# A sixth slot for the ring of expert weights, ten end buffers for the output projection, and 4 KB of descriptor scratch for GpSimd

## The chip, the cores and the metric

The kernel runs on all 8 cores of one Trainium2 chip, one program with other data on each core. A core has TensorE (PE, matmuls into PSUM), VectorE (DVE), ScalarE (ACT), GpSimd (POOL) and SyncE (SP), and 16 DMA engines that all queues of the core share. The metric is the device time of the slowest core in microseconds.

## The reference

A layer norm is followed by causal attention (16 heads of 128, rotary positions and RMS norm on q and k) and by a mixture of 32 experts of which each token takes 4. Both results are added to the input. Cut to what matters:

```python
xn = _layernorm(x, axis=-1)                      # x: 4 x 2048 x 2048
x = x + attention(xn, W_qkv, W_o) + ffn(xn, gate, gate_up_proj, down_proj)

# ffn
gate_up = jnp.einsum('TD,EDF->TEF', x, gate_up_proj)        # 32 experts, 2048 -> 2 x 768
g, u = jnp.split(gate_up, 2, axis=-1)
next_states = jnp.einsum('TEF,EFD->TED', u * jax.nn.silu(g), down_proj)
next_states = (next_states * router_weights[..., None]).sum(axis=1)   # top 4, normalized
```

## The kernel before

Each core owns 1024 tokens of one sequence (8 tiles of 128) and keeps all 2048 of it, normalized and transposed, in xnT for the attention. Everything is written out by hand: each engine has one program (run_tensor, run_vector, run_scalar, run_gpsimd, run_sync), all walk the same list SCHED, and semaphores tie them together.

The stages are these. In the start 16 tiles of x are loaded by SP into xstage, normalized into xn_tmp, transposed by PE into xnT, and the router's tables are made (tabS: which tokens a block gathers; widx: which weights). In the middle the expert steps and the attention steps are interleaved. An expert has two blocks of 128 tokens, m = 2e and x = 2e + 1. Steps of a block are TX (transpose of the 128 gathered rows in xg), GU 0 to 3 (gate and up, a quarter each), HT (transpose of the hidden values) and DN 0 and 1 (down). The output projection (steps W, four column groups og by eight token tiles tb) comes after all of them.

The expert weights are 6 pieces for each expert, 192 in all. A piece is 3 MB of float32 in HBM and is cast by the DMA to 1.5 MB of bf16 in one of NR = 5 slots of the ring. Piece n lies in slot n % NR. Block m reads it first; then GpSimd issues an indirect load of the same slot (load_other, line 1186), which moves nothing where both blocks use the same expert. When block x has read it as well, GpSimd issues the load of piece n + NR (load_piece, line 1181). In the start GpSimd loads the first NR pieces as soon as the memory that xn_tmp and xstage share with the ring is free.

All of GpSimd's DMAs go through one queue in the order of its program: ring pieces, gathers of tokens (line 1195), scatters of expert results to y_scr (line 1203), attention weights into the four wring buffers (line 1192), and the 16 pieces of the output projection's weights (load_wo, line 1210). Their descriptors are written into a scratch at the low end of SBUF, 16 KB of each partition by default, which is why the tensors begin at SB_BASE = 16512.

The tail: SP stores ao_scr (line 1299), then waits for one of the last ring pieces and for all of these stores, and loads attn_out (4 MB) and resid (8 MB, the original x, line 1307), which takes the memory of xnT. PE runs the W steps on attn_out and the wo pieces; DVE adds each PSUM tile to resid (line 1092), which needs resid landed; SP loads the sixteen y4b tiles, 2 MB each, into three buffers (line 1319), DVE sums each into resid with the router's weights (line 1102), and ACT issues the stores of out. The 16 wo pieces are numbered j = 4 og + c // 4. Before, they cycle through 11 buffers: wring 0 to 3 for j % 11 < 4, and wend 0 to 6, which lie in the ring's memory from RING + 32768 on:

```python
    def wo_buffer(j):
        if j % 11 < 4:
            return wring[j % 11], w_in[j % 11], w_count(48 + j % 11 + 4 * (j // 11))
        return wend[j % 11 - 4], we_in[j % 11 - 4], 16 * (j // 11 + 1)
```

The first four are loaded when the last head's projections release wring. Seven follow behind the last scatter, four when the first column group is done, and the last one when the second is.

Of the kernel before, what the change touches and what calls it, by code (L numbers as in the profile page):

```python
# [7 lines left out]
BF16 = mybir.dt.bfloat16  # L8
# [6 lines left out]
P = 128  # L15
# [9 lines left out]
NT = TOWN // P  # L25
# [4 lines left out]
NR = 5  # L30
# [9 lines left out]
SB_BASE = 16512  # L40
# [124 lines left out]
def build_nc():  # L165
    nc = bass.Bass("TRN2", target_bir_lowering=False)
# [16 lines left out]
    def at(name, shape, dtype, off):  # L183
# [34 lines left out]
    wend = [at(f"wend{i}", [P, 2048], BF16, RING + 32768 + i * 4096) for i in range(7)]  # L218
    xstage = [at(f"xstage{i}", [P, D], F32, off) for i, off in enumerate(
        (M0 + 8192, M0, AT + 25600, AT, RING + 36864, RING + 45056, RING + 53248))]  # L220
    xn_tmp = [at(f"xn_tmp{i}", [P, D], BF16, off) for i, off in enumerate(
        (M0 + 16384, M0 + 20480, WR + 8192, WR + 12288, RING + 24576, RING + 28672, RING + 32768))]
# [99 lines left out]
    we_in = [sem(f"we_in{i}") for i in range(7)]  # L322
# [43 lines left out]
    def w_count(w):  # L366
        return 16 * (w // NW + 1)
# [3 lines left out]
    def wo_buffer(j):  # L371
        if j % 11 < 4:
            return wring[j % 11], w_in[j % 11], w_count(48 + j % 11 + 4 * (j // 11))
        return wend[j % 11 - 4], we_in[j % 11 - 4], 16 * (j // 11 + 1)
# [845 lines left out]
    def run_gpsimd(gpsimd):  # L1220
# [9 lines left out]
        load_piece(gpsimd, 1)  # L1230

# [4 lines left out]
        load_piece(gpsimd, 2)  # L1236
        gpsimd.wait_ge(ln_out, 12)
        load_piece(gpsimd, 3)
# [7 lines left out]
        load_piece(gpsimd, 4)  # L1246
# [6 lines left out]
        for kind, u, v in SCHED[LEAD:]:  # L1253
            if late is not None and kind not in ("TX", "HT"):
                scatter_y(gpsimd, late[0], late[1])
                if late == (NB - 1, 1):

                    for j in range(4, 11):
                        load_wo(gpsimd, j)
                late = None  # L1260
            if kind in ("V", "Q", "W"):
# [5 lines left out]
                if kind == "W" and v == NT - 1 and u < 2:  # L1267
                    a_filled(gpsimd, kind, u, v)
                    for j in range(4 * u + 11, min(4 * u + 15, 16)):
                        load_wo(gpsimd, j)  # L1270
# [5 lines left out]
            elif kind in ("GU", "DN"):  # L1276
                piece = NPC * (u // 2) + (v if kind == "GU" else 4 + v)
                bank, n = MU[("GU", u, v) if kind == "GU" else ("DN", u, 2 * v + 1)]
                gpsimd.wait_ge(m_full[bank], n + 1)
                if u % 2 == 0:  # L1280
                    load_other(gpsimd, piece)
                elif piece + NR < NE * NPC:
                    load_piece(gpsimd, piece + NR)
                if kind == "DN":
                    late = (u, v)
# [145 lines left out]
```

## Time and profile before

| what | us |
|---|---|
| median of 3 runs | 2511.45 |
| lowest and highest run | 2508.58, 2512.48 |
| profiled execution, first to last instruction, slowest core (core 0) | 2493.4 |
| the same, fastest core (core 6) | 2451.2 |
| PE busy on core 0 | 2093.6 |
| GpSimd busy on core 0 | 543.6 |
| DVE, ACT busy on core 0 | 940.8, 992.8 |

The span of the profiled execution is 18.05 us below the median of the runs; start and end of the program lie around it. Busy time is what an engine spent in its instructions. The time of a DMA is told in two ways: from its issue to its landing, which includes what stands before it in its queue, and as the share of the 16 DMA engines' time that packets take in a window. GB/s are bytes as they are written, so a load that is cast from float32 to bf16 reads twice as many.

### The profile page before, as it was taken

The numbers are of one execution on the slowest core, as the hardware profiler recorded it, in microseconds if no ns is written. First come the engines' busy times: TensorE is split into PE (matmuls) and PEld (weight loads), VectorE is DVE, ScalarE is ACT, GpSimd is POOL, SyncE is SP. The second block draws the span as 40 slices with busy tenths as digits, with TensorE's granted clock in tenths as the row PEclk, the third lists the DMA queues.
The fourth block names the chain that finished last, engine by engine and source line by source line (L and its number), as shares of the span: only waits on it lengthen the run. The fifth ranks groups of instructions, "written<-read, shape, count | busy, mean of one in ns | idle before, by whom it ended". The sixth has DMA issues, their size and how long they took to land.

```text
span 2493.4 us, 39760 instructions; the slowest of 8 cores (2451.2 to 2493.4 us)
## 1 busy us (share of the span) xinstructions
PE 2093.6 (84%) x12721; PEld 1203.9 (48%) x12899; DVE 940.8 (38%) x2005; ACT 992.8 (40%) x1967; POOL 543.6 (22%) x645
## 2 busy tenths in 40 slices
PE   3479789988898989888898989897988899887691
PEld 3345445644464547444654456444644464443240
DVE  6723342344324432434242423342243324342177
ACT  5833444354425442445344433443353424452000
POOL 0022222222222222222222222222122222222000
PEclk9689999999999999999999999999999999998796
DMA  9989999999999999999999999999989999999999
GB/s 281 197 151 179 172 176 174 178 174 178 178 182 170 180 171 182 167 181 175 183 160 179 179 184 174 165 179 184 177 163 184 169 179 177 183 177 228 266 263 336
DMA packets 109847, 469.78 MB, mean 188 GB/s; under 512 B 49872, under 2 KB 54096, under 8 KB 79952
## 3 DMA queue, kind: packets, MB, share of 16 engines
q0 software_dynamic: 92304, 386.20, 88.0%
q1 hardware_dynamic: 12608, 67.15, 8.4%
q10 hardware_dynamic: 4736, 13.88, 1.4%
q8 instruction: 113, 1.85, 0.3%
q14 instruction: 86, 0.70, 0.1%
HBM read 1373.13 MB, written 83.89 MB: 584 GB/s over the span
## 4 chain that ended last, share of the span: by engine, by line
PE 58%; DMA 23%; DVE 6%; ACT 4%; issue 4%; DVEq 2%; another core or an unknown queue 2%; ACTq 1%; SPq 0%; POOLq 0%
PE PM L556 20%; DMA ring<-wall 17%; PE PA L478 11%; PE PM L578 11%; PE PA L446 8%; DMA y4b<-y_scr 3%; DMA xstage<-x_tiles 2%; DVE resid L1102 2%; PE PM L535 1%; PE PA L511 1%; PE PA L496 1%; PE PA L498 1%; PE PA L524 1%; ACT sl L689 1%
## 5 line engine op out<-in xcount | busy, mean ns | idle before, releaser
L556 PE MATMUL PM<-ring,xT 128*128 128x384 bf16 x4096 | 723.9, 332 | 63.7 <-DMA ring<-wall 51.4
L556 PEld LDWEIGHTS PM<-ring,xT 128*128 128x128 bf16 x4096 | 401.9, 99 | 341.3 <-issue 87.0
L578 PE MATMUL PM<-ring,hT 128*128 128x512 bf16 x1466 | 381.8, 412 | 75.7 <-DVE hT L1164 31.3
L1186 POOL DMA_INDIRECT ring<-wall,widx x192 | 196.5, 1023 | 777.0 <-PE PM L556 414.4
L478 PE MATMUL PA<-xnT,wring 128*128 128x512 bf16 x1506 | 343.8, 379 | 2.1 <-ACT q_sb L658 0.3
L687 ACT ACTIVATE sl<-gs 128x192 f32<-128x192 f32 x256 | 92.9, 363 | 584.5 <-DVE gs L1068 584.5
L578 PEld LDWEIGHTS PM<-ring,hT 128*128 128x128 bf16 x1536 | 156.2, 104 | 264.2 <-issue 126.8
L1068 DVE TENSOR_SCALAR gs<-PM 128x192 f32<-128x192 f32 x256 | 91.2, 356 | 431.7 <-PE PM L556 430.2
L1075 DVE TENSOR_TENSOR gs<-gs,sl 128x192 f32<-128x192 f32 x256 | 91.6, 358 | 419.2 <-ACT sl L691 419.2
L1181 POOL DMA_DIRECT2D ring<-wall x190 | 107.3, 565 | 624.0 <-PE PM L578 292.9
L446 PE MATMUL PA<-wring,xnT 128*128 128x256 bf16 x2048 | 237.7, 275 | 4.1 <-DMA wring<-watt 4.1
L478 PEld LDWEIGHTS PA<-xnT,wring 128*128 128x128 bf16 x1536 | 150.3, 98 | 178.2 <-issue 1.5
L446 PEld LDWEIGHTS PA<-wring,xnT 128*128 128x128 bf16 x2048 | 201.7, 99 | 37.2 <-issue 5.1
L669 ACT ACTIVATE attnT<-PA 128x512 bf16<-128x512 f32 (+3 forms) x384 | 165.2, 481 | 116.4 <-PE PA L511 116.2
L1085 DVE COPY yb<-PM 128x512 f32<-128x512 f32 x128 | 88.4, 690 | 282.6 <-PE PM L578 279.8
L496 PE MATMUL PA<-attnT,vbuf 128*128 128x512 bf16 (+3 forms) x360 | 113.3, 328 | 44.9 <-DVE attnT L1054 30.2
L1203 POOL DMA_INDIRECT y_scr<-yb,tabS x128 | 135.1, 1055 | 73.0 <-issue 50.3
L498 PE MATMUL PA<-attnT,onesb2d 128*128 128x512 bf16 (+2 forms) x383 | 122.3, 332 | 5.4 <-ACT attnT L669 2.5
L698 ACT COPY yb<-PM 128x512 f32<-128x512 f32 x128 | 75.0, 586 | 123.3 <-PE PM L578 123.1
L689 ACT ACTIVATE sl<-sl,fconst_sb 128x192 f32<-128x192 f32 x256 | 116.3, 454 | 18.5 <-issue 1.0
L1021 DVE TENSOR_TENSOR qa<-q_sb,rope_sb 128x512 f32<-128x512 bf16 x96 | 66.4, 692 | 123.2 <-ACT q_sb L658 123.2
L511 PE MATMUL PA<-qf,kf 128*128 128x512 bf16 (+3 forms) x375 | 94.4, 332 | 15.6 <-DVE kf L1037 14.7
(145 smaller groups left out, 1933.3 us busy)
## 6 DMA issues: line engine op xcount, KB each, us to landing
ring<-wall POOLq DMA_DIRECT2D x190, 1536.0 KB, 19.8
y4b<-y_scr SPq DMA_DIRECT2D x16, 2048.0 KB, 18.4
wring<-watt POOLq DMA_DIRECT2D x56, 512.0 KB, 12.9
xstage<-x_tiles SPq DMA_DIRECT2D x16, 1024.0 KB, 26.2
resid<-x_tiles SPq DMA_DIRECT2D x1, 8192.0 KB, 56.8
out<-resid ACTq DMA_DIRECT2D x16, 512.0 KB, 18.8
xn_scr<-xn_tmp ACTq DMA_DIRECT2D x8, 512.0 KB, 21.5
ao_scr<-atst SPq DMA_DIRECT2D x32, 128.0 KB, 12.2
```

What stands on the lines that cost most here:

```text
L446: mm = tensor.matmul(out=PA[bank][:, s * 256:(s + 1) * 256], lhsT=xcols(k, (2 * tt + s) * P, P), rhs=wring[(w0 + k // 8) % NW][:, (k % 8) ...
L478: mm = tensor.matmul(out=PA[bank][:], lhsT=wring[w % NW][:, k * HD:(k + 1) * HD], rhs=xcols(k, tg * 512, 512), start=(k == 0), stop=(k == ...
L496: tensor.matmul(out=PA[ab][:, c0:512], lhsT=vbuf[:, kt * 256 + (h % 2) * P: kt * 256 + (h % 2 + 1) * P], rhs=attnT[t % 4][:, c0:512], star ...
L498: tensor.matmul(out=PA[db][:, c0:512], lhsT=onesb2d[:], rhs=attnT[t % 4][:, c0:512], start=first, stop=last, skip_group_check=True).then_i ...
L511: tensor.matmul(out=PA[bank][:, c0:512], lhsT=kf[:, kt * P:(kt + 1) * P], rhs=qf[:, g * 512 + c0:(g + 1) * 512], start=True, stop=True, sk ...
L556: mm = tensor.matmul(out=PM[bank][:, 0:384], lhsT=xT[b % 2][:, k * P:(k + 1) * P], rhs=buf[:, k * 384:(k + 1) * 384], start=(k == 0), stop ...
L578: mm = tensor.matmul(out=PM[bank][:], lhsT=hT[:, j * P:(j + 1) * P], rhs=buf[:, j * 1024 + c * 512: j * 1024 + (c + 1) * 512], start=(j == ...
L669: scalar.activation(out=attnT[t % 4][:, c0:512], in_=PA[bank][:, c0:512], func=AF.Exp).then_inc(a_free[bank], 1)
L689: scalar.activation(out=s[:], in_=s[:], func=AF.Ln, bias=fconst[:, 4:5])
L1181: gpsimd.dma_start(out=ring[n % NR][:], in_=wall_d[n * P:(n + 1) * P, :]).then_inc(r_in[n % NR], 16)
L1186: gpsimd.indirect_dma_start(out=ring[n % NR][:], out_offset=None, in_=wall_d[:], in_offset=bass.IndirectOffsetOnAxis(ap=widx[:, i * 33 + e ...
L1203: gpsimd.indirect_dma_start(out=y4_d[i][:], out_offset=bass.IndirectOffsetOnAxis(ap=tabS[:, NB + b:NB + b + 1], axis=0), in_=yb[i][:], in_ ...
```

## The change

The scratch is made 4096 bytes, SB_BASE follows it down to 4224, and of the 12288 bytes that come free in each partition a sixth ring slot is made (NR = 6). What shares memory with the ring is placed anew: xn_tmp 4 to 6 and xstage 4 to 6 move up by 12288 bytes, so slots 0, 1 and 2 are free from the start. GpSimd loads three pieces instead of two behind the first wait and one in each of the same places as before after that.

The longer ring also holds ten wend buffers instead of seven. Each wo piece 4 to 13 gets one of its own; 14 and 15 take wring 0 and 1. Pieces 4 to 7 are now loaded when PE has done GU 3 of the last block (their memory is that of the ring slots already read), 8 to 13 behind the last scatter, and 14 and 15 when the first column group is done.

```diff
-NR = 5
+NR = 6
...
-SB_BASE = 16512
+SCRATCH = 4096
+SB_BASE = SCRATCH + 128
...
-    nc = bass.Bass("TRN2", target_bir_lowering=False)
+    nc = bass.Bass("TRN2", target_bir_lowering=False, dynamic_dma_scratch_size=SCRATCH)
...
-    wend = [at(f"wend{i}", [P, 2048], BF16, RING + 32768 + i * 4096) for i in range(7)]
+    wend = [at(f"wend{i}", [P, 2048], BF16, RING + 32768 + i * 4096) for i in range(10)]
...
-        (M0 + 8192, M0, AT + 25600, AT, RING + 36864, RING + 45056, RING + 53248))]
+        (M0 + 8192, M0, AT + 25600, AT, RING + 49152, RING + 57344, RING + 65536))]
...
-        (M0 + 16384, M0 + 20480, WR + 8192, WR + 12288, RING + 24576, RING + 28672, RING + 32768))]
+        (M0 + 16384, M0 + 20480, WR + 8192, WR + 12288, RING + 36864, RING + 40960, RING + 45056))]
...
-        if j % 11 < 4:
-            return wring[j % 11], w_in[j % 11], w_count(48 + j % 11 + 4 * (j // 11))
-        return wend[j % 11 - 4], we_in[j % 11 - 4], 16 * (j // 11 + 1)
+        if j % 14 < 4:
+            return wring[j % 14], w_in[j % 14], w_count(48 + j % 14 + 4 * (j // 14))
+        return wend[j - 4], we_in[j - 4], 16
...
         load_piece(gpsimd, 0)
         load_piece(gpsimd, 1)
+        load_piece(gpsimd, 2)
...
-        load_piece(gpsimd, 2)
+        load_piece(gpsimd, 3)
         gpsimd.wait_ge(ln_out, 12)
-        load_piece(gpsimd, 3)
+        load_piece(gpsimd, 4)
...
-        load_piece(gpsimd, 4)
+        load_piece(gpsimd, 5)
...
                 if late == (NB - 1, 1):
 
-                    for j in range(4, 11):
+                    for j in range(8, 14):
                         load_wo(gpsimd, j)
...
-                if kind == "W" and v == NT - 1 and u < 2:
+                if kind == "W" and v == NT - 1 and u == 0:
                     a_filled(gpsimd, kind, u, v)
-                    for j in range(4 * u + 11, min(4 * u + 15, 16)):
+                    for j in range(14, 16):
                         load_wo(gpsimd, j)
...
+                if (kind, u, v) == ("GU", NB - 1, 3):
+                    for j in range(4, 8):
+                        load_wo(gpsimd, j)
```

GpSimd's queue in the start, before. ring_45 to ring_49 are slots 0 to 4, wring_50 to 53 the attention weights, xg the gathers:

```order
L1181 DMA ring_45<-wall 128x6144 [waits x_in6]
L1181 DMA ring_46<-wall 128x6144
L1181 DMA ring_47<-wall 128x6144 [waits m_full1,xs_st4,xs_st5,xs_st6]
L1181 DMA ring_48<-wall 128x6144 [waits ln_out]
L1195 DMA xg<-xn_scr,tabS 128x2048 [waits xs_st0,xs_st1,xs_st2,xs_st3,xs_st4,xs_st5,xs_st6,m_full3,rt_tab]
L1181 DMA ring_49<-wall 128x6144 [waits ln_out]
L1192 DMA wring_52<-watt 128x2048 [waits m_full2,m_full3]
L1192 DMA wring_53<-watt 128x2048
L1195 DMA xg<-xn_scr,tabS 128x2048 [waits m_full1]
```

The same stretch after; ring_45 to ring_50 are now slots 0 to 5, and the numbers of wring are one higher:

```order
L1182 DMA ring_45<-wall 128x6144 [waits x_in6]
L1182 DMA ring_46<-wall 128x6144
L1182 DMA ring_47<-wall 128x6144
L1182 DMA ring_48<-wall 128x6144 [waits m_full1,xs_st4,xs_st5,xs_st6]
L1182 DMA ring_49<-wall 128x6144 [waits ln_out]
L1196 DMA xg<-xn_scr,tabS 128x2048 [waits xs_st0,xs_st1,xs_st2,xs_st3,xs_st4,xs_st5,xs_st6,m_full3,rt_tab]
L1182 DMA ring_50<-wall 128x6144 [waits ln_out]
L1193 DMA wring_53<-watt 128x2048 [waits m_full2,m_full3]
L1193 DMA wring_54<-watt 128x2048
L1196 DMA xg<-xn_scr,tabS 128x2048 [waits m_full1]
```

Four loads stand ahead of the wait for ln_out instead of three, and the first gather has five loads in front of it instead of four.

GpSimd's queue at the end, before. y_scr are the scatters, the wend loads behind them are the wo pieces 4 to 10, and the wring loads 11 and on:

```order
L1203 DMA y_scr<-yb_74,tabS 4096x1024 [waits m_full2,m_full1,m_free0,m_free1]
L1203 DMA y_scr<-yb_75,tabS 4096x1024 [waits m_full3,m_free2,m_free3]
L1210 DMA wend_87<-watt 128x2048
L1210 DMA wend_88<-watt 128x2048
L1210 DMA wend_89<-watt 128x2048
L1210 DMA wend_90<-watt 128x2048
L1210 DMA wend_91<-watt 128x2048
L1210 DMA wend_92<-watt 128x2048
L1210 DMA wend_93<-watt 128x2048
L1210 DMA wring_50<-watt 128x2048 [waits a_full3]
L1210 DMA wring_51<-watt 128x2048
L1210 DMA wring_52<-watt 128x2048
```

The same end after; wend_88 to wend_97 are the ten buffers:

```order
L1211 DMA wend_88<-watt 128x2048 [waits m_full2]
L1211 DMA wend_89<-watt 128x2048
L1211 DMA wend_90<-watt 128x2048
L1211 DMA wend_91<-watt 128x2048
L1204 DMA y_scr<-yb_75,tabS 4096x1024 [waits m_full1,m_free0,m_free1]
L1204 DMA y_scr<-yb_76,tabS 4096x1024 [waits m_full3,m_free2,m_free3]
L1211 DMA wend_92<-watt 128x2048
L1211 DMA wend_93<-watt 128x2048
L1211 DMA wend_94<-watt 128x2048
L1211 DMA wend_95<-watt 128x2048
L1211 DMA wend_96<-watt 128x2048
L1211 DMA wend_97<-watt 128x2048
```

Four of the loads have moved ahead of the last two scatters, and six stand behind them. In both programs the list goes on after a wait for a_full3: before with wring_53 and wend_87, after with wring_51 and wring_52.

## Rows read from the trace of the kernel before

**Rows 1.** the page: busy times, and the share of DMA time in 40 slices

```profile
PE 2093.6 (84%) x12721; PEld 1203.9 (48%) x12899; DVE 940.8 (38%) x2005; ACT 992.8 (40%) x1967; POOL 543.6 (22%) x645
...
DMA  9989999999999999999999999999989999999999
```

**Rows 2.** windows: us, busy us (instructions) per engine, PEclk, DMA share, GB/s

```profile
180.00:2240.00 2060.00, 1841.10 (x11207) 1062.11 (x11368) 724.72 (x1625) 870.19 (x1780) 503.46 (x589) 0.97 0.99 176
```

**Rows 3.** waits of PE, 160 to 2240 us: total us, times, longest

```profile
PE PM L556 <- DMA ring<-wall: 50.9, 27, 3.5
...
PE PM L578 <- DMA ring<-wall: 26.6, 8, 4.9
```

**Rows 4.** windows of 3.6 us in the middle, columns as in rows 2

```profile
1289.40:1293.00 3.60, 3.55 (x18) 1.60 (x17) 1.92 (x4) 1.99 (x3) 1.35 (x2) 1.00 0.23 24
```

**Rows 5.** timeline of GpSimd: start, us, instruction [idle before, releaser]

```profile
1291.09 0.55 POOL L1181 DMA_DIRECT2D ring<-wall  x1 [10.73 <-PE PM L578]
```

**Rows 6.** timeline of DVE and PE when resid has landed

```profile
2338.57 3.02 DVE L1092 TENSOR_TENSOR resid<-resid,PA 128x512 f32<-128x512 f32 x4 [39.88 <-DMA resid<-x_tiles]
...
2339.40 1.86 PE L524 MATMUL PA<-wring,attn_out 128*128 128x512 bf16 x4 [23.51 <-DVE resid L1092]
```

**Rows 7.** waits from 2370 us to the end

```profile
DVE resid L1102 <- DMA y4b<-y_scr: 17.2, 12, 3.8
```

**Rows 8.** timeline of GpSimd in the start

```profile
72.64 1.63 POOL L1181 DMA_DIRECT2D ring<-wall  x3 [35.19 <-DMA xstage<-x_tiles]
84.43 0.53 POOL L1181 DMA_DIRECT2D ring<-wall  x1 [10.16 <-ACT xn_tmp L731]
...
118.56 0.56 POOL L1181 DMA_DIRECT2D ring<-wall  x1
```

**Rows 9.** line 1181, the plain ring loads: ns min/median/max, first and last; landing us

```profile
L1181 POOL DMA_DIRECT2D ring<-wall x190: 527/567/603, 72.6 to 2245.0; - x190
...
DMA to landing us min/median/max: 10.8/19.8/36.2
```

**Rows 10.** windows in the start, columns as in rows 2

```profile
110.00:121.00 11.00, 4.95 (x48) 4.57 (x48) 4.84 (x14) 9.28 (x12) 1.61 (x2) 0.66 0.51 90
...
143.00:157.00 14.00, 13.27 (x83) 8.00 (x84) 3.98 (x11) 4.57 (x11) 3.87 (x5) 0.88 0.39 72
```

**Rows 11.** timeline of PE at the second gather

```profile
143.03 1.32 PE L535 MATMUL PM<-identb,xg 128*128 128x128 bf16 x16 [3.36 <-DMA xg<-xn_scr,tabS]
```

**Rows 12.** transposes of line 535: idle before them; gathers of line 1195: landing

```profile
  DMA xg<-xn_scr,tabS: 3.4, 1
...
DMA to landing us min/median/max: 4.8/16.7/24.8
```

**Rows 13.** timeline of GpSimd at the end

```profile
2300.40 3.82 POOL L1210 DMA_DIRECT2D wend<-watt  x7
...
2384.42 0.54 POOL L1210 DMA_DIRECT2D wend<-watt  x1 [25.50 <-PE PA L524]
```

**Rows 14.** chain of waits: start, us, what

```profile
2283.84 2.62 PE PM L556 x16
```

**Rows 15.** DMA issues, all: count, KB each, median us to landing

```profile
resid<-x_tiles SPq DMA_DIRECT2D x1, 8192.0 KB, 56.8
...
attn_out<-ao_scr SPq DMA_DIRECT2D x1, 4096.0 KB, 18.8
```

**Rows 16.** windows at the end, columns as in rows 2

```profile
2281.00:2300.00 19.00, 12.31 (x57) 5.65 (x58) 4.41 (x9) 3.56 (x8) 3.56 (x4) 0.91 0.95 307
2300.00:2320.00 20.00, 15.61 (x63) 6.63 (x64) 0.00 (x0) 0.00 (x0) 4.22 (x8) 0.86 1.02 298
2320.00:2338.50 18.50, 0.00 (x0) 0.00 (x0) 0.00 (x0) 0.00 (x0) 0.00 (x0) 0.50 1.02 257
...
2365.00:2375.00 10.00, 9.95 (x47) 4.54 (x47) 5.21 (x5) 0.00 (x0) 0.00 (x0) 1.00 1.02 150
```

**Rows 17.** the page, DMA issues

```profile
ao_scr<-atst SPq DMA_DIRECT2D x32, 128.0 KB, 12.2
```

More of the change, by code:

```diff
@@ L321, in build_nc @@
     y4_in = [sem(f"y4_in{i}") for i in range(3)]
-    we_in = [sem(f"we_in{i}") for i in range(7)]
+    we_in = [sem(f"we_in{i}") for i in range(10)]
     cmb_dve = sem("cmb_dve")
```

## The prediction

> **What bounds the kernel now.** I read the page first, then windows by stage, then the waits of TensorE and GpSimd, then the end. On the page [rows 1] PE is busy for 84% of the span, and the DMA engines are in the nines in 38 of 40 slices: two resources are near their limit, and which of them paces the kernel has to be read by stage. From 180 to 2240 us PE is busy for 1841.1 of 2060 us and the DMA share is 0.99 [rows 2]. That share is a sum over packets which can overlap, so 0.99 may hide some more idle time than 1%. In this stretch PE waits 50.9 + 26.6 = 77.5 us, in 35 waits of at most 4.9 us, for loads of the weight ring [rows 3]. So the middle is nearly balanced with the DMA engines a little ahead, and most waits of PE for weights are waits for bandwidth. But there are moments in which the DMA engines have nothing to do: from 1289.4 on their share is 0.23 for 3.6 us [rows 4], and inside it GpSimd, which had sat idle for 10.73 us until PE released a slot, issues the next ring load [rows 5]. That is what a slot too few looks like: all five full and the queue empty.
>
> The end is different. Everything stands until the 8 MB load of resid lands: DVE's first addition comes after 39.88 us of idle time, at 2338.57, and PE has a gap of 23.51 us [rows 6]. From there the tail is DVE's work, 16 sums between the last additions, with 17.2 us of waits for y4b [rows 7].
>
> **Part 1, the start.** Before, three pieces are issued at 72.64 us, one at 84.43, one at 118.56 [rows 8]. After, it is four, one and one, behind the same waits (first order excerpt). The added piece takes DMA time in the start and is missing from the middle. What a piece is worth in the middle: 190 plain loads from 72.6 to 2245.0, 2172.4 / 189 = 11.5 us each [rows 9]. What it costs in the start: 1.57 MB at the 176 GB/s of [rows 2] is 8.9 us; from 110 to 121 us the DMA share is 0.51, which is 5.4 us of idle time for it [rows 10]. So 3.5 us are pushed into what follows in the same queue: gather 0, the last piece, two wring loads and gather 1, for which TensorE already waits 3.36 us at 143.03 [rows 11]. I round up to 4 for that transpose and for the release of slot 0 after it. From 143 to 157 us the DMA share is only 0.39 [rows 10], so nothing else is late. Sum 11.5 - 4 = 7.5, taken as **7 us gained**. Bounds: 11.5 if the piece lies fully under idle time, 0 if the start is delayed by as much as it gains.
>
> **Part 2, the middle.** With a sixth slot each load can be asked for one piece (11.5 us) earlier. All 35 ring waits are shorter than that, so without a limit of bandwidth all 77.5 us would go; that is one bound. The other is 0: where bandwidth alone counts the lead is worth something once, and that is part 1. What can be won in between is idle time of the DMA engines: 0.01 of 2060 us is 20 us [rows 2], and the moment above alone holds 0.77 x 3.6 = 2.8 us of it [rows 4], ended by a slot. It is shorter than the lead. I take three quarters of the 20, **15 us gained**, nearer to the lower bound, since it is a DMA share of 0.99 that has to be improved. The 176 GB/s are bytes as written; most of them are float32 cast to bf16, so the reading side moves not quite twice as much. The Trainium skill (HBM Reference, Specifications (TRN2)) gives each of two cores that stream from one HBM about 358 GB/s; by that rule the middle already runs at its ceiling, the idle moments of a core are used by its neighbour, and the 15 us would be 0. The profile of one core does not exclude it; its consequence is rival B.
>
> More pieces in the queue make what stands behind them wait longer. Gathers land in 16.7 us in the median, at most 24.8, and PE waits only once for one [rows 12]. I cost this at nothing, since a wait behind a transfer doesn't stop the DMA engines; rival D has the other case.
>
> **Part 3, the scratch.** GpSimd's 190 plain ring loads take 527 to 603 ns each [rows 9]: with 16 KB none of them stalls for room for its descriptors. With 4 KB I cost it at 0; the other end is rival E.
>
> **Part 4, the end.** Four wo loads move up from behind the last scatter (2300.40, [rows 13]) to behind the last gate-up step, whose matmuls end at 2286.5 (2283.84 + 2.62, [rows 14]); six instead of seven stand behind the last scatter; two instead of five come late (second order excerpt). attn_out lands in 18.8 us and resid in 56.8 [rows 15], so both are issued near 2281.5; until 2300 attn_out has the engines nearly to itself. From 2281 to 2338.5 the engines moved 307 x 19 + 298 x 20 + 257 x 18.5, together 16.5 MB [rows 16]. attn_out and resid are 4.2 + 8.4 = 12.6 MB, four scatters 1 to 2 MB; the rest is about 2.4 MB, or 4.5 wo loads of 0.52 MB as written. That many got through before resid. After the change nearly all ten can: attn_out's rows are short (2 KB), and a queue of short rows gets few bytes beside one with longer rows. The row for that is the 128 KB store of ao_scr, eight rows of 1 KB for each of 16 engines, which takes 12.2 us to land beside ring loads [rows 17]. So 5.5 more loads come ahead of resid. While nothing but wo loads moves the rate is 150 GB/s [rows 16], 3.5 us for one: 5.5 x 3.5 = 19 us, and 4 x 3.5 = 14 us if only the four that are issued early get ahead. I take **16 us lost**, resid later against the end of the experts, and DVE's additions one for one with it. Bounds: 0 (SP's two loads keep their place) and 25 (seven loads' worth).
> The Trainium skill (DMA: Bandwidth & Descriptors, Queues, rings and completion order) says that an engine serves its queues in turn, whole packets at a time, typically 9 to 17 descriptors. By that several short rows go in one turn, and the cost would be nearer to 8 than to 16 us; the 12.2 us for eight short rows an engine speak against it. It belongs to rival C.
>
> What comes back: the wo load at 2384.42 [rows 13] leaves the stretch in which DVE waits for y4b. 17.2 us is all there is, one load is 3.5; I take **3 us gained**. The other late loads come before the first y4b buffer is free again, and I count nothing for them.
>
> **Sum.** Against the span of 2493.4 us: -7 - 15 + 16 - 3 = -9 us, a span of 2484.4. The median of the runs is 18.05 us above the span shown; 2511.45 - 9 = **2502.5 us**.
>
> **Rivals.** A, the forecast: 2497 to 2508, chance 0.42. It needs most ring waits gone and resid late.
> B, bandwidth alone: no DMA idle time is recovered, because the transfers get longer by what they gain in start. -7 + 0 + 16 - 3 = +6: 2517.5, chance 0.14. It is the case on the other side: from a gain of less than 4 us in the middle on the change is no longer faster by 0.2%, and at 0 it is slower. For it speaks the row of nines on the page [rows 1].
> C, SP's loads keep their place wholly or by half: +0 to +8 in place of +16, 2486.5 to 2494.5, chance 0.18. For it speaks the 18.8 us of attn_out, though measured with an empty rival queue.
> D, the deeper queue holds up the gathers: 16.7 + 11.5 = 28.2 us is 3.4 more than the longest landing now (24.8), which PE bore without a wait. At 32 of the 64 blocks that makes 109 us of waits, against 77.5 that go: -7 + 31 + 13 = +37, 2548, chance 0.04. It decides where a gather takes over 24.8 us.
> E, the scratch stalls GpSimd: with a quarter of the memory, say four waits for an empty queue of 19.8 us [rows 9]: -9 + 79 = +70, 2581, chance 0.03.
> F, half of it: the start gives nothing, or PE's own chains hold it so that the slot is hardly used: 0 - 8 + 16 - 3 = +5 at most, 2511 to 2516, chance 0.19.
>
> **How the numbers follow.** 0.2%, 5 us, is about what a measurement of this kernel can tell from no change. Below 2506.4 lie most of A (0.37) and C (0.18): faster 0.55. Within 5 us: the rest of A (0.05) and F (0.19): 0.24. Above: B, D and E, 0.21. The range leaves out D and E (0.07), the lower end of C (0.06) and the upper end of B (0.05): 2486 to 2520. A's own range is 2497 to 2508.
>
> **What would show it.** Six plain ring loads issued by 121 us, and the transposes of gather 1 at about 147, not 143. PE's ring waits in the middle under 30 us, not 77.5. Experts ended about 22 us earlier. attn_out landing in 35 to 50 us, resid in over 70. y4b waits near 14 us. It is wrong if GpSimd's plain ring loads take over 0.7 us in the median, if the last gate-up step ends less than 10 us earlier, or if resid lands within 60 us.

## The result and the profile after

| kernel | median us | lowest and highest of 6 runs |
|---|---|---|
| before | 2510.86 | 2506.09, 2513.47 |
| after | 2504.94 | 2499.84, 2732.78 |

In two of the six executions of after the cores of one die had a lower granted clock and the time was longer; the medians printed here are over all executions, the ratios over the others alone. The ratio is 0.9967, with a 95% interval of 0.9955 to 0.998: the changed kernel is 0.2 to 0.45% faster. 2502.5 us had been forecast. The sum is near, but several of its terms are not, as the profile after shows first.

Page of after (slowest core 7, span 2503.8 us), busy times and DMA share in 40 slices, then the middle and the start as windows (columns as in rows 2). They answer to rows 1, 2 and 10:

```profile
PE 2108.5 (84%) x12899; PEld 1202.7 (48%) x12899; DVE 941.4 (38%) x2005; ACT 993.3 (40%) x1967; POOL 543.9 (22%) x645
...
DMA  9989999999999999999999999999999999999999
```

```profile
180.00:2240.00 2060.00, 1854.13 (x11371) 1060.03 (x11369) 726.00 (x1626) 870.75 (x1781) 503.82 (x590) 0.97 1.01 176
...
110.00:121.00 11.00, 4.48 (x41) 4.19 (x40) 3.84 (x14) 8.99 (x11) 1.62 (x2) 0.50 1.03 170
```

From 110 to 121 us the DMA share was 0.51 at 90 GB/s [rows 10] and is 1.03 at 170 now: the added load does fill the idle time of the start. In the middle the share rose from 0.99 to 1.01; it is a sum over packets that can overlap, so it can pass 1.

Timeline of GpSimd in the start and of PE at the first two gathers (start, us, instruction, idle before and its releaser), against rows 8 and 11:

```profile
71.54 2.11 POOL L1182 DMA_DIRECT2D ring<-wall  x4 [35.22 <-DMA xstage<-x_tiles]
83.41 0.53 POOL L1182 DMA_DIRECT2D ring<-wall  x1 [9.75 <-ACT xn_tmp L732]
...
117.56 0.58 POOL L1182 DMA_DIRECT2D ring<-wall  x1
```

```profile
132.02 1.87 PE L536 MATMUL PM<-identb,xg 128*128 128x128 bf16 x16 [6.26 <-DMA xg<-xn_scr,tabS]
...
147.91 1.86 PE L536 MATMUL PM<-identb,xg 128*128 128x128 bf16 x16 [5.70 <-DMA xg<-xn_scr,tabS]
```

Six pieces are issued by 118 us. But PE now waits for both first gathers, 12 us together, where it had waited 3.36 us for the second alone [rows 11], and the second block's transposes start at 147.9 instead of 143.0.

Waits of PE from 160 to 2240 us (total us, times, longest), against rows 3:

```profile
PE PM L557 <- DMA ring<-wall,widx: 54.1, 30, 4.0
...
PE PM L579 <- DMA ring<-wall,widx: 25.8, 8, 5.2
```

These are 79.9 us in 38 waits, where 77.5 us in 35 stood before. The sixth slot has not made them go, and the last gate-up step ends at 2294.7 us here, where it ended at 2286.5 before. These are two executions at different levels, as the runs below show, and the change can't be read from them alone.

Timeline of GpSimd at the end, DMA issues, and the waits from 2300 us on, against rows 13, 15, 6 and 7:

```profile
2295.44 2.22 POOL L1211 DMA_DIRECT2D wend<-watt  x4
...
2308.85 3.28 POOL L1211 DMA_DIRECT2D wend<-watt  x6
```

```profile
resid<-x_tiles SPq DMA_DIRECT2D x1, 8192.0 KB, 67.3
...
attn_out<-ao_scr SPq DMA_DIRECT2D x1, 4096.0 KB, 24.4
```

```profile
DVE resid L1093 <- DMA resid<-x_tiles: 43.5, 1, 43.5
...
DVE resid L1103 <- DMA y4b<-y_scr: 15.2, 8, 2.9
```

resid lands 67.3 us after its issue instead of 56.8, attn_out 24.4 instead of 18.8 (both are issued 12 to 13 us ahead of the four early wo loads), and the waits for y4b are 15.2 us instead of 17.2.

One profile of each kernel does not carry a sum here. The profile of before has a span of 2493.4 us, 13 us under the lowest of its timed runs, that of after one of 2503.8, and the level moves: the median of the kernel before was 2491.8 to 2511.4 us in the four calls of the experiments. All ratios below are against runs of before in the same call, and stage times are means over the eight cores of one execution:

| profile | second gather transposed | experts end | resid landed | DVE's last addition | PE's ring waits | DVE's y4b waits |
|---|---|---|---|---|---|---|
| before, run before_again | 140.4 | 2275.4 | 2314.8 | 2465.4 | 61.5 | 16.5 |
| slot alone | 147.3 | 2264.4 | 2296.7 | 2451.5 | 51.7 | 20.5 |
| slot, no preload | 141.0 | 2265.8 | 2296.0 | 2452.6 | 56.6 | 22.9 |
| new end alone | 139.9 | 2278.1 | 2335.3 | 2484.6 | 64.9 | 13.4 |
| after, run after_again | 147.5 | 2271.1 | 2313.6 | 2460.8 | 45.7 | 13.1 |
| after, first comparison | 148.8 | 2293.8 | 2331.5 | 2483.5 | 72.2 | 18.1 |

They are read from each core's timeline: the start of PE's second group of transposes of xg, its last down matmul, DVE's first and last addition into resid, PE's waits from 160 to 2240 us. A mean differs by a few microseconds between executions, so only differences above that are read. The last two rows are the same kernel: between calls at different levels its middle differs by over 20 us. Two of these profiles are of executions above the median of their kernel, that of the new end alone by 9 us (2512.79) and that of after_again by 6 (2481.59).

### The profile page after: what moved, and what is told of

Read it like the earlier page. It is cut to its first block, busy times and chain, and to the rows that moved or that the text cites. A ratio compares the mean times of both kernels' runs of the same rounds, so it can differ in the third digit from the quotient of the medians.

```text
span 2503.8 us, 39937 instructions; the slowest of 8 cores (2464.5 to 2503.8 us)
## 1 busy us (share of the span) xinstructions
PE 2108.5 (84%) x12899; PEld 1202.7 (48%) x12899; DVE 941.4 (38%) x2005; ACT 993.3 (40%) x1967; POOL 543.9 (22%) x645
## 3 DMA queue, kind: packets, MB, share of 16 engines
q0 software_dynamic: 92304, 386.20, 89.4%
## 4 chain that ended last, share of the span: by engine, by line
PE 57%; DMA 24%; DVE 7%; issue 4%; ACT 4%; DVEq 2%; another core or an unknown queue 2%; ACTq 0%; POOL 0%; SPq 0%; POOLq 0%
PE PM L557 19%; DMA ring<-wall,widx 19%; PE PA L479 11%; PE PM L579 10%; PE PA L447 8%; DMA y4b<-y_scr 2%; DMA xstage<-x_tiles 2%; DVE resid L1103 2%; PE PM L536 1%; PE PA L525 1%; DMA xg<-xn_scr,tabS 1%; PE PA L512 1%; PE PA L497 1%; ACT sl L690 1%
## 5 line engine op out<-in xcount | busy, mean ns | idle before, releaser
L579 PE MATMUL PM<-ring,hT 128*128 128x512 bf16 x1536 | 390.5, 407 | 68.2 <-DVE hT L1165 32.4
L497 PE MATMUL PA<-attnT,vbuf 128*128 128x512 bf16 (+3 forms) x384 | 121.9, 330 | 46.2 <-DVE attnT L1055 31.3
L499 PE MATMUL PA<-attnT,onesb2d 128*128 128x512 bf16 (+3 forms) x384 | 122.1, 330 | 0.0
## 6 DMA issues: line engine op xcount, KB each, us to landing
resid<-x_tiles SPq DMA_DIRECT2D x1, 8192.0 KB, 67.3
```

The source lines that it names most:

```text
L497: tensor.matmul(out=PA[ab][:, c0:512], lhsT=vbuf[:, kt * 256 + (h % 2) * P: kt * 256 + (h % 2 + 1) * P], rhs=attnT[t % 4][:, c0:512], star ...
L499: tensor.matmul(out=PA[db][:, c0:512], lhsT=onesb2d[:], rhs=attnT[t % 4][:, c0:512], start=first, stop=last, skip_group_check=True).then_i ...
L579: mm = tensor.matmul(out=PM[bank][:], lhsT=hT[:, j * P:(j + 1) * P], rhs=buf[:, j * 1024 + c * 512: j * 1024 + (c + 1) * 512], start=(j == ...
```

## The experiments

**The kernel before, once more.**

> The kernel before itself, unchanged, for a second profile and for the scatter between executions of one program. In the first pair of profiles the DMA engines' idle moments all but vanish after the change and yet the experts end later (2306.2 us on core 7 after, 2297.8 us on core 0 before). Theory: a single profile is not comparable to within 10 us, so this one may end the experts anywhere from 2290 to 2315, with DMA idle moments as in the first profile. Rival: the first profile is typical, this one repeats it within 3 us, and then the sixth slot has made the middle slower. Time: ratio 1.000, 0.998 to 1.002.

2491.82 us, ratio 1.0 (0.9961 to 1.0039). The spans of the cores come in two kinds: 2484.7 and 2455.7, 2455.0 and 2483.7, 2480.1 and 2448.9, 2489.0 and 2456.6 us. In each pair of neighbours (0 and 1, 2 and 3, and so on) one core is about 30 us ahead of the other. Which of the two it is changes from one execution to the next: core 0 is behind here and in the first profile, core 7 was behind there (2487.6) and is ahead now. So it does not hang on the core. On the mean of the cores the experts end 3 us earlier than in the first profile of before (2275.4, 2278.6), so that profile was typical of this level. The page's row of DMA shares is now the one shown for after, so the 8 that is missing there is no mark of the change.

**The scratch alone.**

```diff
-SB_BASE = 16512
+SCRATCH = 4096
+SB_BASE = SCRATCH + 128
...
-    nc = bass.Bass("TRN2", target_bir_lowering=False)
+    nc = bass.Bass("TRN2", target_bir_lowering=False, dynamic_dma_scratch_size=SCRATCH)
```

> The kernel before with 4 KB of descriptor scratch and tensors 12288 bytes lower, all else as before. Theory: costs nothing, ratio 0.999 to 1.001, plain ring loads 567 ns in the median. Rival E of the prediction, in a mild form: GpSimd waits for room, some DMA instructions of several us, ratio above 1.004.

2491.99 us, ratio 0.9991 (0.9964 to 1.0018). The plain ring loads take 527 to 595 ns, 567 in the median, as in rows 9. A quarter of the scratch costs nothing here.

**The sixth slot alone** (with the smaller scratch that makes room for it, and the old end of 11 buffers). Cut to the ring; the buffers that share its memory move as in the whole change.

```diff
-NR = 5
+NR = 6
...
+        load_piece(gpsimd, 2)
...
-        load_piece(gpsimd, 2)
+        load_piece(gpsimd, 3)
```

> The changed kernel with the sixth slot, but with the output projection's weights in 11 buffers and in the order of before. Theory (the prediction's sum): start -7, middle -15, end 0, so -22 us, ratio 0.991, and 13 us faster than the change. Rival 1, bandwidth alone: -7 us or less, ratio 0.997 to 1.0, since idle moments of the DMA engines come back as longer transfers, and then the end of the changed kernel costs about nothing. Rival 2: the gain sits in the end, ratio 1.0 or above.

2468.60 us, ratio 0.9901 (0.9878 to 0.9925): 23.6 us between the medians, where the sum of parts 1 and 2 was 22. This is the fastest of all kernels here. PE's ring waits on the slowest core, 6, against 50.5 + 26.2 us on the slowest core of before in the same call:

```profile
PE PM L557 <- DMA ring<-wall,widx: 39.8, 21, 4.1
...
PE PM L579 <- DMA ring<-wall,widx: 16.8, 8, 4.3
```

**The new end alone** (five slots, ten wend buffers, after's order of the wo loads, and with them the smaller scratch and a wring that lies 12288 bytes higher, as in after). Cut to the wo loads:

```diff
-    wend = [at(f"wend{i}", [P, 2048], BF16, RING + 32768 + i * 4096) for i in range(7)]
+    wend = [at(f"wend{i}", [P, 2048], BF16, RING + 32768 + i * 4096) for i in range(10)]
...
-                    for j in range(4, 11):
+                    for j in range(8, 14):
...
+                if (kind, u, v) == ("GU", NB - 1, 3):
+                    for j in range(4, 8):
+                        load_wo(gpsimd, j)
```

> The ten end buffers and their order, with 4 KB of scratch, but the ring with five slots as before. Theory (the prediction's sum): +16 - 3 = +13 us, ratio 1.005, resid landing over 70 us after its issue. Rival: the end costs nothing or gains a few us, ratio 0.997 to 1.0, since SP's loads are held up by less than was reckoned and the tail gets back what they lose.

2503.84 us, ratio 1.0057 (1.004 to 1.0075), 11.7 us slower. resid lands 57.2 us behind the experts' end on the mean core, not 39.4 (+17.8), and the y4b waits fall from 16.5 to 13.4. Here both terms of part 4 are seen at the size that was forecast, +16 and -3.

**The whole change, in a call of its own.**

> The changed kernel itself, for a profile on the same chip as the others. Theory (sum of the parts as measured alone): sixth slot 0.990 and end 1.0057 give 0.9958. Rival: the two parts don't add, since with six slots the experts end later against attn_out's issue than with five (in the first profile after, resid landed 67 us after its issue, in the end-only kernel 74): then the end costs less than 14 us and the ratio is 0.992 or below.

2475.22 us beside 2491.78, ratio 0.9937 (0.992 to 0.9953). That is 16.6 us, where the first comparison's ratio makes 8; the two intervals do not meet (0.9955 to 0.998), in a call in which before stood at 2492 and not 2511 us. Where the level itself lies can be read: of the changed kernel's two profiles the one in the higher call has a middle longer by 21.4 us on the mean core (2136.6 against 2115.2) and ring waits longer by 26.5, with a granted clock of 0.97 there and 0.96 to 0.97 in the other. So the level is one of the ring's transfers and not of the clock. What sets it, and why the gain depends on it, stays open.

The experts end only 4.3 us earlier than before on the mean core, and the last gate-up step 3.7 us. Against the slot alone the last addition is 9.3 us later, and 6.7 of these already stand at the experts' end. How much of that is the new end and how much this execution, at a granted clock of 0.935 to 0.945 over the span where the slot alone had 0.943 to 0.951, is not told by one profile of each.

**The slot without the preload.** Piece 5 is issued only when the slot of piece 0 comes free, so the start is that of before. Against the slot alone:

```diff
-        load_piece(gpsimd, 3)
         gpsimd.wait_ge(ln_out, 12)
-        load_piece(gpsimd, 4)
+        load_piece(gpsimd, 3)
...
-        load_piece(gpsimd, 5)
+        load_piece(gpsimd, 4)
...
                 elif piece + NR < NE * NPC:
+                    if piece == 0:
+                        load_piece(gpsimd, 5)
                     load_piece(gpsimd, piece + NR)
```

> The sixth slot with the end of before, but the sixth piece is not loaded in the start: pieces 0 to 4 are issued where the kernel before issues them, piece 5 only when PE has released slot 0, just ahead of piece 6. Theory: part 1 of the sum, the preload, is worth 7 us, so 7 us slower than the sixth slot with the preload (0.990): 0.993, and TensorE's second transposes of gathered rows at 140 us, not 147. Rival: the preload delays the start by as much as it gives, 0.990. Second rival: the lead of one piece is the whole gain, 0.998 or above.

2469.05 us, ratio 0.9908 (0.9888 to 0.9928), against 0.9901 (0.9878 to 0.9925) with the preload in another call. Each interval is some 5 us wide to either side, so the stage times have to say more. PE's timeline of core 5 at the first two gathers:

```profile
126.21 1.86 PE L536 MATMUL PM<-identb,xg 128*128 128x128 bf16 x16 [1.88 <-ACT xnT L740]
...
140.60 1.87 PE L536 MATMUL PM<-identb,xg 128*128 128x128 bf16 x16 [4.23 <-DMA xg<-xn_scr,tabS]
```

The start is back to that of before, the middle takes 7.7 us longer than with the preload (2116.5 against 2108.8 on the mean core, from the end of the fourth gate-up step to the experts' end), while the second gather is transposed 6.3 us earlier (141.0 against 147.3), and the two nearly cancel.

The same two profiles show for which cores the slot works. Take of each pair the core that is behind and the one that is ahead, in before_again and here, and the middle of each:

| four cores | before | slot, no preload | slot alone |
|---|---|---|---|
| behind | 2142.6 | 2122.4 | 2115.7 |
| ahead | 2111.7 | 2110.6 | 2101.9 |

Without the preload the cores that are behind win 20 us and those that are ahead win 1. These are from one profile of each; the scratch alone, which should be as before, has 2142.1 and 2116.3, so such a mean carries some 5 us. The kernel's time is that of the slowest core, so it sees the 20.

**The wo loads held back behind resid,** in the slot kernel (seven of them) and in the changed one (all ten).

```diff
                 if late == (NB - 1, 1):
+                    gpsimd.wait_ge(res_in, 16)
```

> The sixth slot with the eleven buffers of before, and GpSimd waits for resid's landing before it issues the seven wo loads behind the last scatter. Theory: resid's landing is on the path one for one, so it lands 12 to 16 us earlier against the end of the experts, the loads of the second column group (14 us for four) are there before PE is through the first (28 us), and y4b waits grow by some 5 us: ratio 0.986. Rival: the tail is bound by the bytes it moves, the y4b waits grow by as much as resid gains: 0.990.

> The changed kernel, but all ten wo loads of the end buffers stand behind resid's landing instead of four behind the last gate-up step and six behind the last scatter. Theory: the changed kernel loses in the end because wo loads get ahead of attn_out and resid; without that it is at least as fast as the sixth slot alone, ratio 0.987, resid landing under 50 us after its issue. Rival: ten loads (35 us) then stand before or beside the first three y4b loads (19 us), more than the 32 us until the first sum, so y4b waits rise by 10 us and more: 0.991.

2473.73 us (0.993, 0.991 to 0.995) and 2474.30 us (0.9928, 0.9907 to 0.9949); the theories had 0.986 and 0.987, the rivals 0.990 and 0.991. resid now lands 44.8 and 46.2 us after its issue on the slowest cores, and some 22 us behind the experts' end on the mean core instead of 32 and 42. Nothing of this arrives at the end. The waits from 2260 us on, slot kernel with the wait, slowest core 7:

```profile
DVE resid L1093 <- PE PA L525: 35.8, 8, 14.3
...
DVE resid L1103 <- DMA y4b<-y_scr: 23.4, 12, 4.1
...
PE PA L525 <- DMA wend<-watt: 8.5, 3, 6.4
```

DVE waits for PE, PE for the wo pieces, and the stretch from resid's landing to the last addition grows from 154.8 to 167 us. What the end must move before it can finish is the same, only the order has changed.

**All ten wo loads behind the last scatter,** in the changed kernel.

```diff
-                    for j in range(8, 14):
+                    for j in range(4, 14):
...
-                if (kind, u, v) == ("GU", NB - 1, 3):
-                    for j in range(4, 8):
-                        load_wo(gpsimd, j)
```

> The changed kernel, but none of the wo loads is issued ahead of the last scatter: all ten stand behind it, in front of the two late ones. It tells the ten buffers from the early issue of four loads. Theory (what costs in the new end is wo loads that get ahead of attn_out and resid): with attn_out issued some 22 us before the experts end, it has landed by the last scatter and only resid is overtaken, by ten loads in place of the seven of the sixth slot with the old end: resid lands 3 to 8 us later against the experts' end than there (32 us), y4b waits of DVE fall from 20 to about 14, ratio to before 0.990 to 0.993. Rival (it makes no difference when the four are issued, the number of loads ahead of resid counts): resid 42 us behind the experts' end as in the changed kernel, ratio 0.9935 or more.

2474.88 us beside 2495.57, ratio 0.9922 (0.9905 to 0.9939). The ratio is as the theory had it, but not for its reasons: resid lands 29.4 us behind the experts' end on the mean core, not 3 to 8 us later than with the slot alone (32.3), and the y4b waits are 22.6 us, not 14, although the late load of the second column group is gone. So the waits for y4b don't shrink because a load has left their stretch. They are short where resid is late (13.1 at 42.5 us, 13.4 at 57.2) and long where it is early (20.5 at 32.3), with before (16.5 at 39.4) and the first profile of after (18.1 at 37.7) between. Whether the ratio itself differs from the changed kernel's 0.9937 is not shown, as the intervals overlap.

**The same with five slots.**

> Five slots and the ten buffers of the new end, but all ten wo loads behind the last scatter, none behind the last gate-up step: the kernel with the new end alone (1.0057 of before), with only the early issue of four loads undone. Theory (the four early loads get ahead of attn_out, which with five slots is issued only 18 us before the experts end, and so of resid): resid lands 38 to 44 us behind the experts' end as before, not 57, attn_out in about 20 us, not 31, and the time is that of before, ratio 0.999 to 1.002. Rival (the number of loads in front of resid counts, ten where seven were, whenever they are issued): resid 48 us or more behind the experts' end, ratio 1.004 or more.

2510.02 us beside 2511.41, ratio 0.9982 (0.9956 to 1.0009), resid 41.8 us behind the experts' end: the loss of the new end is gone with the early issue of four loads, though ten loads stand behind the last scatter where seven stood. DMA issues and DVE's first addition on core 6, first of the new end alone, then with all ten behind the last scatter (the experts end at 2255.6 and at 2313.0 us):

```profile
resid<-x_tiles SPq DMA_DIRECT2D x1, 8192.0 KB, 75.6
...
attn_out<-ao_scr SPq DMA_DIRECT2D x1, 4096.0 KB, 38.3
...
2314.96 3.02 DVE L1094 TENSOR_TENSOR resid<-resid,PA 128x512 f32<-128x512 f32 x4 [58.52 <-DMA resid<-x_tiles]
```

```profile
resid<-x_tiles SPq DMA_DIRECT2D x1, 8192.0 KB, 58.3
...
attn_out<-ao_scr SPq DMA_DIRECT2D x1, 4096.0 KB, 20.8
...
2354.05 3.02 DVE L1094 TENSOR_TENSOR resid<-resid,PA 128x512 f32<-128x512 f32 x4 [40.17 <-DMA resid<-x_tiles]
```

**Half the bytes of each ring load,** with five slots and with six. The kernels leave out half the columns of every plain load once the slots have been filled, so their values are not the reference's; the indirect loads stay whole.

```diff
-            gpsimd.dma_start(out=ring[n % NR][:],
-                             in_=wall_d[n * P:(n + 1) * P, :]).then_inc(r_in[n % NR], 16)
+            cut = PW if n < NR else PW // 2
+            gpsimd.dma_start(out=ring[n % NR][:, 0:cut],
+                             in_=wall_d[n * P:(n + 1) * P, 0:cut]).then_inc(r_in[n % NR], 16)
```

> The kernel before, but every plain ring load from piece 5 on moves only half its columns (the other half of the slot keeps older weights): the values computed are not the reference's, the instructions are the same. Of the 1.57 MB of a piece as written 0.79 MB is left. Theory (in the middle PE waits for the ring because the DMA engines can't deliver faster): the ring waits of PE, 61.5 us on the mean core, go nearly to zero, and the middle is shorter by at least that: a time of 2400 to 2435 us, ratio 0.965 to 0.977. Rival (PE's own chains set the middle, the ring waits are only what is left over of them): the waits go but others grow, ratio above 0.985. The stretch from the end of the experts on has no ring loads and should be as before.

> The kernel with the sixth slot and the old end (0.990 of before), with the same halved ring loads from piece 6 on: again not the reference's values. Theory (the sixth slot gains by filling idle moments of DMA engines that are the bound): with half the bytes nothing is left for it to gain in the middle, and since the piece that is preloaded still costs the start some microseconds, the time is within 5 us of the halved kernel with five slots, on either side. Rival (the slot gains by something else than bytes: the order of the releases, or the length of a load from issue to landing): it stays 15 us or more faster than the halved kernel with five slots.

2400.02 us (0.9611, 0.9597 to 0.9625) and 2404.60 us (0.962, 0.9603 to 0.9638), both beside 2495.57. The five-slot kernel is 95.5 us faster with half the bytes, more than the 60 to 90 that were expected. Its ring waits, 61.5 us on the mean core, go to nothing on seven cores and to 1.3 us on one. The mean core's experts end 82.9 us earlier (2192.5), so some 20 us of its middle go beside the ring waits, and no row here settles them. Its end is not shorter: from the experts' end to the last instruction it takes 199.8 us instead of 193.8. Much of the rest of the 95.5 is that the slowest core no longer stands so far above the mean one: 9 us (2401.3 and 2392.2) instead of 20 (2489.0 and 2469.2). And the sixth slot, which gained 23.6 us with whole loads, gains nothing now: the two intervals overlap. Windows of the middle (columns as in rows 2), first before in its first call, then slot alone, then half with five slots, then half with six:

```profile
180.00:2100.00 1920.00, 1733.27 (x10650) 995.26 (x10648) 670.07 (x1498) 805.05 (x1641) 466.35 (x547) 0.97 0.99 176
```

```profile
180.00:2100.00 1920.00, 1746.52 (x10755) 1002.51 (x10754) 680.13 (x1521) 813.76 (x1662) 472.17 (x553) 0.97 1.01 178
```

```profile
180.00:2100.00 1920.00, 1796.92 (x11123) 1033.54 (x11121) 708.73 (x1585) 849.22 (x1735) 492.15 (x576) 0.98 0.65 112
```

```profile
180.00:2100.00 1920.00, 1797.50 (x11150) 1035.85 (x11148) 707.94 (x1585) 848.23 (x1735) 492.06 (x577) 0.98 0.60 112
```

With whole loads the slot shows 105 more matmuls in the same 1920 us; with half loads both kernels show some 370 to 500 more, at a DMA share of 0.65 and 0.60. So in the middle the transfers are the bound, and the slot's gain exists only against that bound. A halved load is also shorter from issue to landing, so waits and gain alone would fit a bound by that time too; that the DMA share falls from 0.99 to 0.65 with them, and the differences between neighbours go, speaks for the rate. These differences are 8.3, 3.5, 3.5 and 4.7 us with five slots, where they were about 30.

## Why the prediction was right, and where it was not

The forecast was 9 us gained. 8 us came in the first comparison and some 16 in the second, so that the number lies so near is in part luck, of the call and of errors that cancel. Of its signs the gather at 147 us, the plain loads at 567 ns and y4b waits near 14 us (15.2 and 13.1) came; ring waits under 30 us, attn_out in 35 to 50 us and resid in over 70 did not (24.4 and 67.3 us on the slowest core of the first profile after, 23.2 and 64.4 on the mean core of the second). "Experts ended about 22 us earlier" holds only for the slowest core, and better for the slot alone: 2276.7 instead of 2300.3 us, and 2282.0 for the whole change. On the mean core it is 11.0 and 4.3 us, and there the sign "if the last gate-up step ends less than 10 us earlier" is met by the changed kernel, with 3.7 us.

**What bounds the kernel.** "Nearly balanced with the DMA engines a little ahead" is shown by the halved loads, though 95.5 us is more than a little.

**Part 1 failed in size.** Its step "I round up to 4 for that transpose" counted one wait. The piece displaced both first gathers, and the start became 6.9 us longer on the mean core (147.3 against 140.4). The middle got 7.7 us from it, not 11.5. By these stage times the preload is worth 1 us or nothing, not 7; the ratios, 0.9901 and 0.9908, agree but could not tell it alone. This was the bound that the text named, a start delayed by as much as it gains.

**Part 2 was too small, and its picture incomplete.** Without the preload the slot is worth 22.7 us (2469.05 beside 2491.78), not 15. On the slowest core these are 23.0 us of the middle (2149.2 to 2126.2), and an end in which resid is 4.2 us nearer and DVE's stretch 8.3 us longer. So the 22 us of parts 1 and 2 are right as a sum by luck, by one term 6 us too large and one 8 us too small. "Ring waits under 30 us" failed clearly: 51.7 us on the mean core from 61.5. At a bound of bandwidth, waits for a transfer are where the bound shows, and they don't vanish when the bound moves by one per cent. What moved is the rate of the slowest core: 178 GB/s instead of 176, 1.1%, which over 2060 us is 23 us, the size of the gain, though the rate is printed to no more than a whole GB/s.

The step that failed in its picture is "What can be won in between is idle time of the DMA engines", read from one core. The cores that were ahead already moved 179 GB/s before and gained 1 us from the slot without the preload, with an uncertainty of some 5; those behind gained 20. In the mean of the pair 10.6 us of the middle were found, the rest is that neighbours stand nearer together (gaps of 11 to 25 us with the slot alone, of some 30 before). That a longer queue gives the slower neighbour a better share fits this, but was not tested by itself.

The prediction weighed the rule of the Trainium skill (HBM Reference, Specifications (TRN2)) by which each of two streaming cores gets about 358 GB/s. As an estimate from rows, the plain ring loads read 190 x 3.15 MB in 2172 us, 275 GB/s [rows 9], and the 56 attention weight loads of 1.05 MB add 27; gathers, scatters and expert stores come on top. The trace agrees with the rule in that the middle stands near a ceiling which fewer bytes lift, and does not show where it lies; it differs in the consequence that rival B drew: there were still 18 us of middle on the mean core and 27 on the slowest for the sixth slot and its preload to find. B is refuted by 0.9901. Of its mechanism, that one neighbour uses what the other leaves, the uneven gains above show something.

**Part 3 hit:** 0.9991, and 567 ns a load. E is out. D is out too: no wait of PE for a gather stands in the middle of any of these kernels.

**Part 4 hit alone, and failed in the sum.** With five slots the end costs 17.8 us at resid against a forecast of 16. The step's count, though, "5.5 more loads come ahead of resid", put part of it on the loads behind the last scatter: with all ten there the loss is gone. It is the four early ones that cost. On core 6 of the new end alone SP issues attn_out at 2238.68 and resid at 2239.10, GpSimd its four loads at 2244.58, and still they get ahead: attn_out takes 38.3 us to land, not 20.8, and resid, behind it in the same queue, 75.6 us, not 58.3. Core 6 is the extreme: on the mean of the eight cores attn_out takes 32.9 us in the one kernel and 19.8 in the other, 13.1 more. The bound of the step that counted only the four, 14 us, was the better model, and of the 17.8 us at resid some 4 stay over it.
The Trainium skill's rule on queues (DMA: Bandwidth & Descriptors, Queues, rings and completion order), served in turn by whole packets, had been weighed as a cost nearer to 8 us. 17.8 us measured is above that, and the 12.2 us of ao_scr [rows 17] was the better guide.
With six slots the same end costs less: the slot alone stands at 0.9901 (0.9908 without preload, in the call of the changed kernel) and the change at 0.9937, which is 6 to 9 us and not 13. The intervals overlap a little, so the size is less sure than the sign. resid lands 42.5 us behind the experts' end there, 10.2 more than with the slot alone, and the y4b waits give back 7.4 (20.5 to 13.1). The prediction added the parts as if they did not touch; but the slot also changes the end. With it the last plain ring load is issued 67.7 us ahead of the experts' end, not 55.2, and attn_out 22.5 us, not 18.3, and resid lands 32.3 us behind the experts' end instead of 39.4. So SP's two loads have a longer lead on the four early ones. With five slots these are issued 6 us behind attn_out, with six 10 to 13 us behind it. In the second profile of after the three cores with a lead of 12.0 us or more have attn_out in 16.4 to 19.7 us, as without early loads, and the five with 10.4 to 11.2 us in 22.5 to 29.7. In the first profile of after, with leads of 11.4 to 13.9 us, six of the seven cores that show the landing have 15.6 to 19.6 us and one 24.4. That is the step which failed in the sum: the prediction took over from before a lead of some 5 us (2281.5 to 2286.5) and did not ask what the slot does to it. The lead was not varied by itself.
The "3 us gained" for a load that leaves the y4b stretch had the right size and the wrong cause: with the late load of the second column group gone but resid early, the waits are 22.6 us. An earlier resid is paid back in the tail, as the two kernels with a wait for resid show as well.

**The level.** That the median lies 18.05 us above the span because "start and end of the program lie around it" is wrong. In the runs the time is 1.5 to 1.7 us above the slowest span (2505.32 and 2503.8 for after, 2490.55 and 2489.0 for before). The profile of before was of a faster execution, of the level that later calls show. The forecast was a difference added to the median, so the number did not suffer.

## What to carry to other kernels

Halve the bytes of a stream and look again: if the waits vanish and the gain of the extra buffer vanishes with them, the stream is the bound, and one more slot is worth little, here 1%. Where neighbours share that bound, look at all cores: here the slot without its preload took 23 us from the middle of the slowest core and 11 from that of the mean one. A load moved earlier must be asked what it overtakes; here four small loads 6 us in the wake of a 4 MB load of another queue cost 12 us, and the same four some 14 us later nothing. Where a change has two parts, measure each alone: one part lost (1.0057) while the other gained (0.9901), and the better kernel was the one without the first.

## What was not expected of the hardware

Neighbouring cores differ by some 30 us of span with whole loads (2484.7 and 2455.7 us) and by 3.5 to 8.3 us with half of them, so the difference comes from the transfers. A 4 MB load of short rows took 32.9 us instead of 19.8 to land, on the mean of eight cores, when four loads of 0.5 MB were issued in another queue 6 us behind it: 13.1 us, nearly all of the 14 that four such loads need by themselves at 3.5 us each [rows 16]. The loads issued later went ahead almost as if they had been first. And GpSimd's scratch for descriptors can be 4 KB instead of 16 at no measurable cost for 92304 packets of its queue.
